# A graph network of four layers on one core: 4752 meetings in place of 4896 in layer 2's list

## The chip, the cores and the metric

The kernel runs on one core of one Trainium2 chip. The core has five engines with queues of their own: TensorE (PE, with its weight loads as PEld), VectorE (DVE), ScalarE (ACT), GpSimd (POOL) and SyncE (SP), and sixteen DMA engines that they share. The metric is the device time of one execution in microseconds (us), lower is better.

## The reference

A feature matrix x of 6250 nodes by 128 features goes through four layers of a graph network over 206250 edges. Each layer normalises x, applies a ReLU, computes a message sum over the edges, and adds the result to x. Layer 2, which the change touches, averages the features of a node's neighbours:

```python
edge_index = jnp.stack([src, dst])
...
h = jnp.maximum(_layernorm(x, axis=-1), 0.0)
x = x + _L2_gnn_ref(h, edge_index, L2_gnn_Wl, L2_gnn_bl, L2_gnn_Wr, L2_gnn_br)
...
tgt = edge_index[0]
nbr = edge_index[1]
agg_sum = jax.ops.segment_sum(x[nbr], tgt, num_segments=n)
deg = jax.ops.segment_sum(jnp.ones((edge_index.shape[1],), x.dtype), tgt, num_segments=n)
agg = agg_sum / jnp.maximum(deg, 1.0)[:, None]
out = jax.nn.relu(x @ Wl + bl + agg @ Wr + br)
norm = jnp.linalg.norm(out, axis=1, keepdims=True) + 1e-06
return out / norm
```

## The kernel before

The nodes are cut into NB = 49 blocks of 128. The edges have been sorted on the chip, by the block of their source and within it by their destination, and laid out in NTX = 1792 tiles of up to 128 edges, two tiles to a pair, in which every pair belongs to one source block. Some tiles hold no edge at all: the second of a block's last pair, where that is so, and those that no block needs.

Layer 2 sums messages without fetching a row per edge. A **meeting** is a tile together with one destination block in which the tile has edges. For each meeting TensorE multiplies two one-hot matrices (which source row, which destination row an edge has) into a 128x128 matrix of edge counts (the loop's line L2055, "build"), ScalarE copies that from PSUM (L2044), and TensorE multiplies it with the features of the destination block, in three bf16 parts (L2066, "apply"). VectorE makes the one-hot matrices (L2082), adds the three parts (L2102) and adds the sum to the source block's rows (L2106).

The stages around it follow each other, each a block of its own with a barrier behind it: l1_finish, l2_lists, l2_nodes, l2_edges, l2_finish, then layer 3 (l3_nodes, l3_edges, l3_finish).

l2_lists makes the list of meetings on the chip, since it depends on the input. `count` is the number of meetings of each tile: the last destination block less the first, plus one. The sums of `count` give each tile the number `at` of its first meeting, with every source block's meetings rounded up to groups of IG = 16. POOL scatters (tile number, block numbers) to these places of `starts` in DRAM, in 14 indirect writes of 128 rows (L1848). The list is read back (L1825), spread over all NJ = 40 x 128 slots by running maxima, and 40 indirect reads of 128 slots each (L1852) fetch the edge numbers of the tile of each slot. VectorE subtracts the block's first number from them in four groups of ten (L1970), and TensorE and ScalarE turn them into `ends_of`, from which the loop makes its one-hot matrices.

l2_edges loops over the list. The number of trips is fixed when the program is built: NMEET // (R * U) with R = 3 and U = 16, so 48 meetings per trip, on PE, ACT and DVE alike. NMEET has to be enough for any input, which an assertion at the top states. A slot behind the last meeting is worked through as any other.

`ch.link(x)` issues x on VectorE and then has VectorE wait until x has ended. An instruction that is issued without it lets the next one start.

Of the kernel before, what the change touches and what calls it, by code (L numbers as in the profile page):

```python
# [7 lines left out]
ALU = mybir.AluOpType  # L8
# [5 lines left out]
P = 128  # L14
# [28 lines left out]
FENCE = -2.0 ** 126  # L43
BY_PAIR = 2 * P + 1
IG = 16
NMEET = 4896
JR = 40
NJ = JR * P
TPP = NTX // P
XW = D + 2  # L50
assert NMEET % (3 * IG) == 0 and NMEET >= NTX + (NB - 1) * NB + (IG - 1) * NB and NJ >= NMEET + 2 * IG and NTX % P == 0 and QC * 2 == TPP
LN_EPS = 1e-5
assert (P * ET - E) <= HALF * P and NH % 2 == 0 and NPX % P == 0 and ET * P >= E + 2 * P
BLOCK_RANGE = "block numbers are clamped to 0..NB-1 where they are made"
# [50 lines left out]
def bc(ap, shape):  # L105
    return ap.broadcast_to(shape)
# [6 lines left out]
def gnn_kernel(nc, ins, out):  # L113
    es = ExitStack()
    sb = lambda shape, dt=F32: es.enter_context(nc.sbuf_tensor(fresh("buf"), shape, dt))
    dram = lambda name, shape, dt=F32: nc.dram_tensor(name, shape, dt).ap()

    rows = dram("edge_rows_by_src", (P * NTR, ROW))
    listed = dram("records_by_dst", (P * ET, 4), I32)
    ordered = dram("edges_by_dst", (P * ET, D))  # L120
    qtab = dram("pair_table", (4, NPX), I32)
    lists = dram("lists_by_dst", (P, 3 * NTX), I32)
    by_loc = dram("records_by_loc", (P * ET, 4), I32)
    no_by_loc = dram("edge_numbers_by_loc", (P * ET, 1), I32)
    loc_rows = dram("loc_rows_by_dst", (NPX, 2 * P), BF16)
    fences = dram("fences_by_dst", (NPX, BY_PAIR))
    table = dram("node_rows", (NP, W))
    table1 = dram("node_rows_ln", (NP, D))
    loc_by_src = dram("loc_rows_by_src", (NPX, 2 * P), BF16)
    running3 = dram("running_weighted_sums", (P, NPAIR + 1, W + HEADS))  # L130
    last_pairs_b = dram("last_pair_by_dst", (1, NB), I32)
    last_pairs = dram("last_pair_by_src", (1, NB), I32)
    running = dram("running_sums", (P, NPAIR + 1, D))
    tile_rows = dram("tile_rows_by_src", (NTX, 2 * P))
    starts = dram("first_meetings", (NJ, 2))
    meet_rows = dram("blocks_of_meetings", (2, NJ), I32)

    with es:
        x_sb = sb([P, NB, D])
        iota = sb([P, P])  # L140
        ident = sb([P, P])
        ones = sb([P, P])
        idx = sb([P, NTX], I32)
        loc = sb([P, NTX])
        blk_a = sb([1, NPX], I32)
        blk_b = sb([1, NPX], I32)
        a_src = sb([P, NB, 1])
        tab = sb([P, NB, W])
        a_parts = tab[:].bitcast(BF16)[:, :, 2 * (D + 2):2 * (D + 2) + 3]
        c = dict(iota=iota, ident=ident, ones=ones, idx=idx, loc=loc, tab=tab, x=x_sb, table=table)  # L150

        constants_phase(nc, ins, c)
        with nc.sbuf_tensor([1, NPX], I32) as runs, nc.sbuf_tensor([1, 1], I32) as unsorted:
            with nc.sbuf_tensor([P, 3, ET], I32) as ends:
                l0_nodes(nc, c, ins, a_src, a_parts, ends)
                rank_phase(nc, c, ins, ends, blk_a, blk_b, last_pairs, last_pairs_b, runs, unsorted, rows, listed, by_loc, no_by_loc, ordered, qtab)
            spread_phase(nc, ins, c, blk_b, runs, unsorted, rows, listed, ordered, qtab, lists, loc_rows, fences)

        with nc.sbuf_tensor([P, NB, W], F32) as agg:
            c["agg"] = agg  # L160
            l0_edges(nc, c, ins, blk_a, a_parts, rows)
            l0_finish(nc, c)
        with nc.sbuf_tensor([P, NB, 3, D], BF16) as tab3, nc.sbuf_tensor([P, NPX], F32) as keep:
            l1_nodes(nc, c, ins, qtab[0:1, :], table1, tab3, keep, loc_by_src)
            l1_edges(nc, c, ins, blk_a, table1, rows, tab3, keep, loc_by_src, running)
        with nc.sbuf_tensor([P, NB, W], F32) as agg:
            c["agg"] = agg
            l1_finish(nc, c, ins, table1, running, last_pairs)
            with nc.sbuf_tensor([P, 2, NJ], BF16) as ends_of, nc.sbuf_tensor([1, NJ], I32) as dst_blk, nc.sbuf_tensor([1, NJ // IG], I32) as src_blk:
                l2_lists(nc, c, qtab, tile_rows, starts, meet_rows, ends_of, dst_blk, src_blk)  # L170
                with nc.sbuf_tensor([P, NB, 3, XW], BF16) as parts:
                    l2_nodes(nc, c, parts)
                    l2_edges(nc, c, ends_of, dst_blk, src_blk, parts)
            l2_finish(nc, c, ins)

        with nc.sbuf_tensor([P, NB, 2 * HEADS], F32) as seg:
            with nc.sbuf_tensor([P, NTX], F32) as final, nc.sbuf_tensor([P, NPX], F32) as fence, nc.sbuf_tensor([P, NPX, HEADS], F32) as adst:
                load_order_by_dst(nc, qtab, lists, idx, loc, final, fence[:])
                l3_nodes(nc, c, ins, seg, adst, qtab[1:2, :])
                l3_edges(nc, c, adst, final, fence[:], loc_rows, fences, running3)  # L180
            l3_finish(nc, c, ins, seg, running3, last_pairs_b)
        store_phase(nc, x_sb, out)
# [1602 lines left out]
def l2_lists(nc, c, qtab, tile_rows, starts, meet_rows, ends_of, dst_blk, src_blk):  # L1785
# [9 lines left out]
    with es:  # L1795
# [5 lines left out]
        of_blk, weighed, per_blk, run = sb([P, QC, NB]), sb([P, QC, NB]), sb([P, NB]), sb([P, TPP])  # L1801
        groups_i, groups, total, begun, delta, lift = sb([P, NB], I32), sb([P, NB]), sb([P, NB]), sb([P, NB]), sb([P, NB]), sb([P, QC])
        first, at, values = sb([P, TPP]), sb([P, TPP], I32), sb([P, TPP, 2])
        st, marks, most, tot, carry, final = sb([JR, P, 2]), sb([JR, 3, P]), sb([JR, 3, P]), sb([JR, 3]), sb([3, JR + 1]), sb([JR, 3, P])
        key, src_b, dst_b, dst_at, turn, blocks, src_of = sb([JR, P], I32), sb([JR, P], I32), sb([JR, P], I32), sb([JR, P]), sb([JR, 2, P]), sb([JR, P], I32), sb([JR, P // IG], I32)
        tile_of, lift_of = sb([P, JR], I32), sb([P, JR])
# [9 lines left out]
        with nc.Block() as block:  # L1816
            @block.sync
            def _(sp):
                sp.dma_start(blki[:], qtab[0:1, :].rearrange("o (p q) -> (o p) q", p=P)).then_inc(blk_in, 16)
                sp.wait_ge(zeroed, 1)  # L1820
                sp.dma_start(starts.rearrange("(a b) w -> a (b w)", a=JR), zero_rows[:]).then_inc(rows_out, 16)
                sp.wait_ge(kept, QC)
                sp.dma_start(tile_rows.rearrange("(p r) k -> p (r k)", p=P), rows[:].rearrange("p r k -> p (r k)")).then_inc(rows_out, 16)
                sp.wait_ge(scattered, 16 * TPP)
                sp.dma_start(st[:], starts.rearrange("(a b) w -> a b w", a=JR)).then_inc(starts_in, 16)  # L1825
                sp.wait_ge(listed, 1)
                sp.dma_start(meet_rows[0:1, :].rearrange("o (a b) -> (o a) b", a=JR), blocks[:]).then_inc(listed_out, 16)
                sp.dma_start(meet_rows[1:2, 0:NJ // IG].rearrange("o (a b) -> (o a) b", a=JR), src_of[:]).then_inc(listed_out, 16)
                sp.wait_ge(listed_out, 32)
                sp.dma_start(dst_blk[:].rearrange("o (a b) -> o a b", a=16), meet_rows[0:1, :].rearrange("o (a b) -> o a b", a=16)).then_inc(listed_in, 16)  # L1830
                sp.dma_start(src_blk[:].rearrange("o (a b) -> o a b", a=16), meet_rows[1:2, 0:NJ // IG].rearrange("o (a b) -> o a b", a=16)).then_inc(listed_in, 16)
                sp.wait_ge(listed_in, 32)

            @block.gpsimd
            def _(pool):
                nc.gpsimd.memset(zero_rows[:], 0.0).then_inc(zeroed, 1)
                nc.gpsimd.iota(bno[:], [[1, NB]], base=0, channel_multiplier=0, allow_small_or_imprecise_dtypes=True)
                nc.gpsimd.iota(tno[:], [[1, TPP]], base=1, channel_multiplier=TPP, allow_small_or_imprecise_dtypes=True)
                nc.gpsimd.iota(jno[:], [[1, P]], base=1, channel_multiplier=P, allow_small_or_imprecise_dtypes=True)
                nc.gpsimd.memset(zeros[:], 0.0)  # L1840
                nc.gpsimd.memset(below[:], 0.0).then_inc(consts, 1)
# [55 lines left out]
            def _(dve):  # L1897
# [13 lines left out]
                ch.link(nc.vector.tensor_reduce(edge_blk[:, 1, :], masked, AX.X, ALU.max))  # L1911
                ch.link(nc.vector.tensor_scalar(flat(edge_blk[:]), flat(edge_blk[:]), 7, None, ALU.logical_shift_right))
                ch.link(nc.vector.tensor_tensor(count[:], edge_blk[:, 1, :], edge_blk[:, 0, :], ALU.subtract))
                ch.link(nc.vector.tensor_scalar(count[:], count[:], 0.0, 1.0, ALU.max, ALU.add))
                ch.link(nc.vector.tensor_tensor(pair_count[:].unsqueeze(2), by_pair(count[:])[:, :, 0:1], by_pair(count[:])[:, :, 1:2], ALU.add))
                ch.link(nc.vector.tensor_tensor(weighed[:], of_blk[:], bc(pair_count[:].unsqueeze(2), [P, QC, NB]), ALU.mult))
                ch.link(nc.vector.tensor_reduce(per_blk[:], weighed[:].rearrange("p q b -> p b q"), AX.X, ALU.add))
# [14 lines left out]
                nc.vector.tensor_reduce(lift[:], weighed[:], AX.X, ALU.add)  # L1932
                ch.link(nc.vector.tensor_tensor(first[:], run[:], count[:], ALU.subtract))
                ch.link(nc.vector.tensor_tensor(first[:], first[:], bc(psB[:, NB:NB + 1], [P, TPP]), ALU.add))
                nc.vector.tensor_tensor(by_pair(at[:]), by_pair(first[:]), bc(lift[:].unsqueeze(2), [P, QC, 2]), ALU.add)
                nc.vector.tensor_copy(values[:, :, 0:1], tno[:].unsqueeze(2))
                ch.link(nc.vector.scalar_tensor_tensor(by_pair(count[:]), bc(blkf[:].unsqueeze(2), [P, QC, 2]), float(P), by_pair(edge_blk[:, 0, :]), ALU.mult, ALU.add))
                ch.link(nc.vector.tensor_scalar(values[:, :, 1:2], count[:].unsqueeze(2), 1.0, None, ALU.add))
# [736 lines left out]
```

## Time and profile before

| | us |
|---|---|
| median of 3 timed runs | 11844.06 |
| lowest, highest | 11843.0, 11853.68 |
| span of the profiled execution, first to last instruction | 10283.7 |
| time of the profiled execution beside its span | not given |
| PE busy in the span | 6978.8 (68%) |
| DVE busy | 6132.2 (60%) |
| POOL busy | 5216.0 (51%) |
| ACT busy | 2692.4 (26%) |

The rows further down come from one profiled execution. Times in them count from the start of its span. The granted clock is a share of TensorE's full speed, 1.00 for 2.4 GHz and 0.50 for 1.2 GHz. Busy time says how long an engine had an instruction under way, not whether anything waited for it; the waits and the timeline tell that.

### The profile page before, as it was taken

How to read it: one execution, taken by the hardware profiler on the slowest of the kernel's cores; microseconds unless marked ns; L12 is line 12 of the kernel's file. 1: busy time of each engine (PE TensorE's matmuls, PEld its weight loads, DVE VectorE, ACT ScalarE, POOL GpSimd, SP SyncE). 2: the span in 40 equal slices, each digit the busy share in tenths (PEclk: the TensorE clock that was granted, in tenths of full speed). 3: DMA queues.
4: the chain of work that ended last, by engine and by line, in shares of the span. 5: the costliest groups of instructions: out<-in, count | busy, mean ns of one | idle time of the engine just before them, and what ended most of it. 6: DMA issues, size and time to landing. Idle time of an engine off the chain costs nothing. (4 is left out here: it accounts for less than half of the span.)

```text
span 10283.7 us, 161996 instructions
## 1 busy us (share of the span) xinstructions
PE 6978.8 (68%) x46439; PEld 5971.3 (58%) x46440; DVE 6132.2 (60%) x14585; ACT 2692.4 (26%) x4442; POOL 5216.0 (51%) x5267
## 2 busy tenths in 40 slices
PE   3543334443377757778877763999984888888885
PEld 2243333333377655666666652666654888888885
DVE  8832222222277776666666654777776666666665
ACT  5022222222255562222222212444441000000000
POOL 0067777777500007777777752000003777777773
PEclk7766666666688878999999986999996666666665
DMA  4055454545544435555555571000002333333335
GB/s 167 13 154 156 157 157 156 157 155 158 154 122 121 120 97 158 148 149 152 152 154 152 155 124 54 0 0 0 0 1 64 104 103 106 106 104 103 104 108 82
DMA packets 1150548, 1137.43 MB, mean 111 GB/s; under 512 B 239363, under 2 KB 959825, under 8 KB 1150117
## 3 DMA queue, kind: packets, MB, share of 16 engines
q1 hardware_dynamic: 948422, 666.82, 23.0%
q0 software_dynamic: 195904, 465.66, 16.7%
q10 hardware_dynamic: 6048, 2.84, 0.1%
q8 instruction: 84, 1.38, 0.1%
q14 instruction: 90, 0.74, 0.0%
HBM read 731.30 MB, written 403.51 MB: 110 GB/s over the span
## 5 line engine op out<-in xcount | busy, mean ns | idle before, releaser
L1051 POOL DMA_INDIRECT buf<-node_rows,buf x1728 | 1745.0, 1010 | 527.5 <-issue 526.3
L1563 POOL DMA_INDIRECT buf<-node_rows_ln,buf x1728 | 1715.5, 993 | 563.4 <-issue 498.0
L717 POOL DMA_INDIRECT edge_rows_by_src<-buf x1728 | 1692.6, 980 | 550.8 <-issue 526.1
L1081 PE MATMUL psum<-buf 128*128 128x128 f32 x1728 | 368.9, 369 | 1306.2 <-DVE buf L1044 1306.2
L1081 PEld LDWEIGHTS psum<-buf 128*128 128x128 f32 x1728 | 300.0, 197 | 1326.6 <-issue 1326.6
L2066 PE MATMUL psum<-parts,buf 128*128 x4896 | 917.2, 329 | 99.5 <-DVE buf L2102 44.8
L809 DVE COPY buf<-buf 128x32 int32<-128x32 int32 x108 | 19.9, 185 | 1469.5 <-DMA buf<-records_by_dst 1469.3
L2044 ACT CAST buf<-psum 128x1024 bf16<-128x1024 f32 x612 | 619.2, 1012 | 693.0 <-PE psum L2055 693.0
L2082 DVE TENSOR_TENSOR buf<-buf,ends_of 128x2048 bf16<-128x2048 bf16 x616 | 727.0, 1222 | 111.5 <-issue 111.5
L2447 PE MATMUL psum<-buf 128*128 128x5 f32 x3456 | 747.9, 354 | 49.3 <-ACT buf L2424 49.3
L2447 PEld LDWEIGHTS psum<-buf 128*128 128x128 f32 x3456 | 738.3, 329 | 63.3 <-ACT buf L2424 63.3
L2217 POOL IOTA buf<- 49x1 f32 x1 | 0.1, 126 | 1458.6 <-POOLq L844 1458.6
L2066 PEld LDWEIGHTS psum<-parts,buf 128*128 128x128 bf16 x4896 | 471.9, 96 | 411.2 <-issue 204.1
L1674 DVE TENSOR_TENSOR buf<-buf 128x512 f32<-128x512 f32 x432 | 298.5, 691 | 656.7 <-DMA buf<-node_rows_ln,buf 631.4
L1207 PE MATMUL psum<-buf 128*128 128x129 f32 x3456 | 551.6, 324 | 199.3 <-DVE buf L1290 187.4
L2455 PE MATMUL psum<-buf 128*128 128x132 f32 x3456 | 652.1, 373 | 24.7 <-DVE buf L2539 24.7
L1578 ACT ACTIVATE buf<-psum 128x512 f32<-128x512 f32 x432 | 257.9, 597 | 1550.9 <-PE psum L1613 1542.1
L2455 PEld LDWEIGHTS psum<-buf 128*128 128x128 f32 x3456 | 637.0, 284 | 26.6 <-issue 26.6
L1609 PE MATMUL psum<-buf 128*128 128x128 f32 x1728 | 287.1, 292 | 525.2 <-DVE buf L1674 524.3
L1207 PEld LDWEIGHTS psum<-buf 128*128 128x128 f32 x3456 | 514.3, 233 | 208.9 <-DVE buf L1290 192.2
L1625 PEld LDWEIGHTS psum<-buf 128*128 128x128 f32 x3456 | 495.1, 206 | 239.1 <-issue 239.1
L736 ACT COPY buf<-psum 128x512 f32<-128x512 f32 x432 | 253.6, 587 | 1411.4 <-PE psum L1081 1410.3
(431 smaller groups left out, 14202.6 us busy)
## 6 DMA issues: line engine op xcount, KB each, us to landing
buf<-edge_rows_by_src SPq DMA_DIRECT2D x114, 1056.0 KB
buf<-edge_rows_by_src SPq DMA_DIRECT2D x110, 1024.0 KB
buf<-in_edge_attr SPq DMA_DIRECT2D x864, 128.0 KB
running_weighted_sums<-buf SPq DMA_DIRECT2D x108, 544.0 KB, 3.5
buf<-loc_rows_by_src SPq DMA_DIRECT2D x110, 512.0 KB, 5.1
buf<-loc_rows_by_dst SPq DMA_DIRECT2D x110, 512.0 KB, 4.6
running_sums<-buf SPq DMA_DIRECT2D x108, 512.0 KB
edge_rows_by_src<-buf SPq DMA_DIRECT2D x139, 260.0 KB, 2.8
```

Source lines behind the costliest of these rows:

```text
L717: nc.gpsimd.indirect_dma_start(rows, bass.IndirectOffsetOnAxis(ap=at[:, h, t:t + 1], axis=0), st[:, h, t, :], None).then_inc(scattered[h], 16)
L1051: nc.gpsimd.indirect_dma_start(rows[:, t, 0:used], None, table, bass.IndirectOffsetOnAxis(ap=stage[:, t:t + 1], axis=0)).then_inc(sem, 16)
L1081: last = nc.tensor.transpose(psT[:, sg % 2, t * P:(t + 1) * P], oh[:, 4 * sg + t, :], c["ident"][:])
L1207: last = nc.tensor.matmul(psA[:, half, q // 3, (q % 3) * W:(q % 3) * W + D + 1], oh[:, t // 2, :, t % 2], rows[:, s, t, 0:D + 1], start=(k ...
L1563: nc.gpsimd.indirect_dma_start(xn[:, j, t, :], None, table1, bass.IndirectOffsetOnAxis(ap=stage[:, j // 4, at:at + 1], axis=0)).then_inc(g ...
L1625: last = nc.tensor.matmul(psT[:, (j + 1) % 2, t * P:(t + 1) * P], hS[:, (j + 1) % 2, t * P:(t + 1) * P], w2[:], start=True, stop=True)
L1674: nc.vector.tensor_tensor(ea[:, g4], ea[:, g4], xn[:, g4], ALU.add).then_inc(partial, 1)
L2044: nc.scalar.copy(meets[:, h % 2].rearrange("p a k -> p (a k)"), psM[:, h % 2].rearrange("p a k -> p (a k)")).then_inc(moved, 1)
L2066: last = nc.tensor.matmul(psO[:, h // 2, 0:3 * XW], meets[:, h % 2, k, :], parts[:, bass.ds(blocks[k], 1), :, :].rearrange("p b w d -> p ( ...
L2082: last = nc.vector.tensor_tensor(to[:, b], bc(iota[:].unsqueeze(1), [P, U // 2, P, 2]), bc(ends_of[:, w, at].rearrange("p (a t) -> p a t", ...
L2447: last = nc.tensor.matmul(psS[:, q, :], oh[:, s, 2 * q + k, :], sel[:, b, 2 * q + k, :], start=(k == 0), stop=(k == 1))
L2455: last = nc.tensor.matmul(sums(q), oh[:, h, 2 * q + k, :], rows[:, h, 2 * q + k, :], start=(k == 0), stop=(k == 1))
```

## The change

A tile without an edge gets no meeting. `count` is now max(last - first + 1, 0), which is 0 for such a tile, where it was max(last - first, 0) + 1. The scatter still writes one row for every tile; the row of a tile with count 0 must not fall on the place of the tile behind it, so it goes to a row of its own behind the list: `aside` is NJ + the tile's number where the count is 0, and 0 elsewhere, and `at` is the larger of the meeting's number and `aside`. `starts` in DRAM is longer by NTX rows for it, and what clears it and reads it back names the first NJ rows. The bound on the number of meetings no longer counts all NTX tiles but the tiles that can hold an edge, so NMEET is 4752.

```diff
-NMEET = 4896
+NMEET = 4752
...
-assert NMEET % (3 * IG) == 0 and NMEET >= NTX + (NB - 1) * NB + (IG - 1) * NB and NJ >= NMEET + 2 * IG and NTX % P == 0 and QC * 2 == TPP
+assert NMEET % (3 * IG) == 0 and NMEET >= (E + NB * (P - 1)) // P + (NB - 1) * NB + (IG - 1) * NB and NJ >= NMEET + 2 * IG and NTX % P == 0 and QC * 2 == TPP
...
-    starts = dram("first_meetings", (NJ, 2))
+    starts = dram("first_meetings", (NJ + NTX, 2))
...
+        sno, aside = sb([P, TPP]), sb([P, TPP])
...
-                sp.dma_start(starts.rearrange("(a b) w -> a (b w)", a=JR), zero_rows[:]).then_inc(rows_out, 16)
+                sp.dma_start(starts[0:NJ, :].rearrange("(a b) w -> a (b w)", a=JR), zero_rows[:]).then_inc(rows_out, 16)
...
-                sp.dma_start(st[:], starts.rearrange("(a b) w -> a b w", a=JR)).then_inc(starts_in, 16)
+                sp.dma_start(st[:], starts[0:NJ, :].rearrange("(a b) w -> a b w", a=JR)).then_inc(starts_in, 16)
...
+                nc.gpsimd.iota(sno[:], [[1, TPP]], base=NJ, channel_multiplier=TPP, allow_small_or_imprecise_dtypes=True)
...
-                ch.link(nc.vector.tensor_scalar(count[:], count[:], 0.0, 1.0, ALU.max, ALU.add))
+                ch.link(nc.vector.tensor_scalar(count[:], count[:], 1.0, 0.0, ALU.add, ALU.max))
+                ch.link(nc.vector.scalar_tensor_tensor(aside[:], count[:], 0.0, sno[:], ALU.is_equal, ALU.mult))
...
-                nc.vector.tensor_tensor(by_pair(at[:]), by_pair(first[:]), bc(lift[:].unsqueeze(2), [P, QC, 2]), ALU.add)
+                ch.link(nc.vector.tensor_tensor(by_pair(first[:]), by_pair(first[:]), bc(lift[:].unsqueeze(2), [P, QC, 2]), ALU.add))
+                nc.vector.tensor_tensor(at[:], first[:], aside[:], ALU.max)
```

VectorE's queue where l2_lists makes `count`, before (L1914 writes `count`, L1915 adds it up by pairs; sem_301 is the semaphore of `ch`, on which a linked instruction's successor waits):

```order
L1913 TENSOR_TENSOR buf<-buf 128x14 [waits sem_301]
L1914 TENSOR_SCALAR buf<-buf 128x14 [waits sem_301]
L1915 TENSOR_TENSOR buf<-buf 128x7 [waits sem_301]
L1916 TENSOR_TENSOR buf<-buf 128x343 [waits sem_301]
L1917 TENSOR_REDUCE buf<-buf 128x49 [waits sem_301]
```

and now (lines are those of the changed file):

```order
L1915 TENSOR_TENSOR buf<-buf 128x14 [waits sem_301]
L1916 TENSOR_SCALAR buf<-buf 128x14 [waits sem_301]
L1917 SCALAR_TENSOR_TENSOR buf<-buf 128x14 [waits sem_301]
L1918 TENSOR_TENSOR buf<-buf 128x7 [waits sem_301]
L1919 TENSOR_TENSOR buf<-buf 128x343 [waits sem_301]
L1920 TENSOR_REDUCE buf<-buf 128x49 [waits sem_301]
```

The row L1917 of the changed kernel, which writes `aside`, stands in the chain between `count` and its sum by pairs. Further on in the same queue, where `at` is written (L1935 before), before:

```order
L1934 TENSOR_TENSOR buf<-buf,psum 128x14 [waits sem_301]
L1935 TENSOR_TENSOR buf<-buf 128x14 [waits sem_301]
L1936 COPY buf<-buf 128x14
L1937 SCALAR_TENSOR_TENSOR buf<-buf 128x14
L1938 TENSOR_SCALAR buf<-buf 128x14 [waits sem_301]
```

and now:

```order
L1937 TENSOR_TENSOR buf<-buf,psum 128x14 [waits sem_301]
L1938 TENSOR_TENSOR buf<-buf 128x14 [waits sem_301]
L1939 TENSOR_TENSOR buf<-buf 128x14 [waits sem_301]
L1940 COPY buf<-buf 128x14
L1941 SCALAR_TENSOR_TENSOR buf<-buf 128x14
L1942 TENSOR_SCALAR buf<-buf 128x14 [waits sem_301]
```

L1938 now writes the meeting's number to `first`, and L1939 waits for it and writes `at`. On POOL one more iota of 128x14 stands among the constants; PE, ACT and SP have the same rows as before, and the trip count of the three loops is a constant in them.

## Rows read from the trace of the kernel before

**Rows 1.** The page: its first line.

```profile
span 10283.7 us, 161996 instructions
```

**Rows 2.** Stretches: length, busy us of PE, PEld, DVE, ACT, POOL (xinstructions), clock, DMA share, GB/s.

```profile
6227.00:6337.00 110.00, 26.53 (x116) 20.83 (x116) 23.11 (x57) 16.33 (x28) 54.31 (x61) 0.56 0.22 66
...
6384.00:7690.00 1306.00, 1203.14 (x9800) 794.79 (x9800) 975.69 (x1228) 619.25 (x612) 0.00 (x0) 1.00 0.00 0
...
7939.00:10210.00 2271.00, 1976.78 (x10612) 1937.57 (x10611) 1540.91 (x4470) 150.72 (x947) 1689.80 (x1673) 0.63 0.40 102
```

**Rows 3.** Groups by line in layer 2's loop: busy us, mean ns | idle before, releaser.

```profile
L2066 PE MATMUL psum<-parts,buf 128*128 x4896 | 917.2, 329 | 99.5 <-DVE buf L2102 44.8 <-issue 18.7 <-ACT buf L2044 0.4
...
L2055 PE MATMUL psum<-buf 128*128 128x128 bf16 x4904 | 381.8, 219 | 51.2 <-DVE buf L2082 51.2
...
L2102 DVE TENSOR_REDUCE buf<-psum 128x130 f32<-128x390 f32 x306 | 172.6, 564 | 157.2 <-PE psum L2066 145.2
```

**Rows 4.** PE's timeline at two places of the loop, and the stretch between.

```profile
6400.33 0.63 PE L2055 MATMUL psum<-buf 128*128 128x128 bf16 x8
...
7675.84 0.63 PE L2055 MATMUL psum<-buf 128*128 128x128 bf16 x8
...
6400.30:7675.80 1275.50, 1177.74 (x9601) 777.90 (x9600) 952.45 (x1200) 607.20 (x600) 0.00 (x0) 1.00 0.00 0
```

**Rows 5.** Waits in the loop, 6400 to 7676 us: total us, times, longest us.

```profile
DVE buf L2102 <- PE psum L2066: 141.4, 201, 0.8
DVE buf L2082 <- issue: 110.4, 100, 1.1
...
PE psum L2066 <- DVE buf L2102: 44.4, 100, 0.5
```

**Rows 6.** Timeline of l2_lists, 6227 to 6248 us: start us, us.

```profile
6227.58 0.99 POOL L1839 IOTA buf<- 40x128 f32 x1
...
6234.89 2.03 DVE L1909 SCALAR_TENSOR_TENSOR buf<-buf 128x1792 f32<-128x1792 f32 x1 [4.82 <-ACT buf L1858]
...
6239.51 0.17 DVE L1914 TENSOR_SCALAR buf<-buf 128x14 f32<-128x14 f32 x1
6239.71 0.17 DVE L1915 TENSOR_TENSOR buf<-buf 128x7 f32<-128x7 f32 x1
...
6245.92 0.17 DVE L1935 TENSOR_TENSOR buf<-buf 128x14 int32<-128x14 f32 x1
6246.01 0.17 DVE L1936 COPY buf<-buf 128x14 f32<-128x14 f32 x1
...
6247.33 1.02 POOL L1848 DMA_INDIRECT first_meetings<-buf  x1 [18.09 <-DVEq L1939]
```

**Rows 7.** Timeline of l2_lists, the last two groups of gathers.

```profile
6311.47 0.95 POOL L1852 DMA_INDIRECT buf<-tile_rows_by_src,buf  x1 [0.30 <-issue]
...
6314.12 1.49 DVE L1970 TENSOR_TENSOR buf<-buf 128x1280 f32<-128x1280 f32 x1 [11.27 <-DMA buf<-tile_rows_by_src,buf]
...
6324.22 0.94 POOL L1852 DMA_INDIRECT buf<-tile_rows_by_src,buf  x1 [0.30 <-issue]
6328.48 1.49 DVE L1970 TENSOR_TENSOR buf<-buf 128x1280 f32<-128x1280 f32 x1 [12.87 <-DMA buf<-tile_rows_by_src,buf]
```

**Rows 8.** Layer 3's loop: its stores of pieces (ns min/median/max, starts); POOL's own waits.

```profile
L2379 SPq DMA_DIRECT2D running_weighted_sums<-buf x108: 353/358/373, 7939.0 to 10210.0; - x108
...
POOL buf L1051 <- issue: 509.8, 1673, 0.3
```

**Rows 9.** DMA queues: the page's; 6410 to 7680 us; 8000 to 10000 us.

```profile
q8 instruction: 84, 1.38, 0.1%
...
DMA packets 0, 0.00 MB, mean 0 GB/s; under 512 B 0, under 2 KB 0, under 8 KB 0
...
q0 software_dynamic: 48672, 102.89, 22.0%
q1 hardware_dynamic: 31160, 105.87, 15.9%
```

## The prediction

> **What bounds the kernel now.** The page's first line gives the profiled execution as a span of 10283.7 us [rows 1]; it gives no other time for it. The three timed runs have a median of 11844.06 us, so 1560.4 us of the timed figure lie outside the span or come from something that the profiled execution did not have. I read the views in this order: the stretches by stage, the instruction groups by line of layer 2's loop, that loop's timeline and waits, then the timeline of the stage that makes the list, and last the stage behind it.
>
> The stretches [rows 2] show that the program is a row of stages one after another, each closed by a barrier. The stretch 6384 to 7690 us is layer 2's loop over meetings: TensorE (PE) is busy for 1203.14 of 1306 us, nothing runs on GpSimd (POOL), and no DMA moves. Nothing of the next stage runs beside it, so whatever the loop loses in length, the whole program loses.
>
> How long is a trip? Groups of the loop [rows 3]: 4896 matmuls that apply a meeting, 4904 that build one (the 8 extra are the one group that is built ahead of the loop), 306 reductions. 4896 meetings over 48 per trip are 102 trips. Two starts of the same place in a trip stand 100 trips apart, at 6400.33 and 7675.84 us [rows 4]; the window between them holds 9601 matmuls by the third row there, one hundred trips of 96 (48 that build, 48 that apply) and one that touches the edge. A trip takes (7675.84 - 6400.33) / 100 = 12.755 us. The granted clock in that window is 1.00, the 2.4 GHz level, so a trip that goes is a trip at full clock, and there is no slow part of the loop from which the last three might be cheaper or dearer.
>
> What sets the 12.755 us is mostly TensorE's own work: 1177.74 us busy in 1275.5. Its waits are small: 44.4 us for VectorE's (DVE) reduction, once per trip, while VectorE waits 141.4 us for TensorE [rows 5]. None of these is changed inside a trip, and the price of a trip as a whole contains them all, the loop's branch included.
>
> **The change part by part.**
>
> *Fewer trips.* NMEET sets the trip count of the three loops in l2_edges (PE, ACT, DVE) and nothing else on the chip: 4896/48 = 102 trips become 4752/48 = 99. Three trips at 12.755 us: **-38.3 us**. The loop body's rows are the same on every engine before and after. What the loop costs at its start and its end, outside the trips, stays once each. The room that the list is written into stays 40 x 128 slots, so the 40 gathers, the transposes and the loads of the block lists keep their number and sizes.
>
> *One more VectorE instruction for `aside`.* It sits in the dependent chain with a wait on its own end: 128x14, as the row before it, L1914, whose successor L1915 starts 0.20 us later [rows 6]. **+0.2 us.** The rewritten L1914 (add, then max, in place of max, then add) is the same instruction with other constants: 0.
>
> *`at` in two steps.* Before, L1935 wrote `at` and the next row started 0.09 us behind it, with no wait between. Now the sum is written with a wait (0.20 us by the same rows), and a further 128x14 instruction follows and overlaps its successor as L1935 did. **+0.2 us.** These 0.4 us lie on the path: POOL waits 18.09 us for this chain before its first scatter (the row at 6247.33), and the scatters, the reload of the list and all the rest queue behind it.
>
> *One more iota on POOL.* It comes before the constants that VectorE waits for at L1905. The iota beside it takes 0.99 us (L1839) [rows 6], so it delays that wait by 0.99 us at most. VectorE then waits 4.82 us for ScalarE at L1909 anyway [rows 6]; that wait covers it. 0; if the cover were gone, up to 1 us.
>
> *Scatters.* Still 14 indirect writes of 128 rows, paced by POOL. Tiles without an edge now write to rows behind the list in place of rows in it. Which row is written changes no count and no size: 0. Nothing reads the rows behind, and the loads and the clearing of `starts` name the same 40 x 128 rows.
>
> *Gathers at the list's tail.* With fewer meetings in the list, up to about 144 more of its 5120 slots lie behind the last meeting and all name the same last tile, which is about one gather of 40 more. The trace hints that such gathers are dear: the third group's wait ends at 6314.12, 1.70 us after POOL was done with that group's tenth gather (6311.47 + 0.95), the last group's at 6328.48, 3.32 us after its tenth (6324.22 + 0.94) [rows 7]. So the tail costs 1.6 us now, over the several gathers that lie in it. One more: between 0 and 1.6 us; I take **+0.3**, the share of one gather among about five.
>
> *What is moved.* l2_nodes, l2_finish and layer 3 start 37.6 us earlier, each behind a barrier, with no transfer that began before it and is still under way; so nothing that they wait for is late. Layer 3's loop writes its pieces from 7939.0 to 10210.0 us, 107 intervals of 21.2 us [rows 8]. There POOL has 1689.80 us busy [rows 2] and 509.8 us between its own gathers [rows 8], together 2199.6 of 2271 us: the gathers' issue paces it, not TensorE's clock (0.63 there). So a shift of the loops against the steps of the clock should change nothing.
>
> Sum: -38.3 + 0.2 + 0.2 + 0 + 0.3 = **-37.6 us** against the span of 10283.7, giving 10246.1. What lies outside the span is unknown to the trace and is taken as a fixed 1560.4 us, so the median goes from 11844.06 to **11806.5 us**, 0.32% less. The measurement of this kernel tells about 0.2%, or 23.7 us, from no change: the three runs lie 10.7 us apart.
>
> **Where a rule of the skill speaks against it.** The two VectorE instructions and the iota push all code behind them, the loops of layers 2 and 3 among it, to other places in the instruction stream. The trace: in the 1270 us of layer 2's loop no DMA packet moves at all, and in 2000 us of layer 3's only the queues q0 and q1 do, the instruction queue (q8 on the page) not at all [rows 9]; both loops run from code that is already there. The Trainium skill, "Runtime: NRT & Kernel Launch", section "Instruction fetch mechanics", says that code comes in pages, that an engine holds only two of them, and that a taken branch to a page which is not held costs a fetch. By that rule a body that came to touch one page more would fetch on every trip; as the trace stands the sum is -37.6 us, and with such a fetch it would have the other sign, as the rival below prices it from rows.
>
> **The rivals.**
>
> *A. The cut is real, but layer 3 gives back part of it (no change that can be measured).* For it: the loops start at another moment, and the granted clock of 0.63 in layer 3 [rows 2] lies between TensorE's two levels, so it changes between them. Against it: POOL paces that stage. To end within 0.2%, 13.9 of the 37.6 us must come back, 0.13 us on each of 108 pieces. Time about 11825 us. Chance 0.08.
>
> *B. A loop pays a stall at each branch back, since its code lies otherwise (slower).* The nearest row for a stall that is an engine's own at the branch back is VectorE's at L2082: 110.4 us in 100 trips, 1.1 us each [rows 5]. VectorE has room for it; TensorE in this loop has not. One such stall more for TensorE would cost 99 x 1.1 = 109 us, so 11844 - 38 + 109 = 11915 us. It decides from 0.38 us per trip on (37.6/99) that nothing is won, and from 0.62 us that the kernel is slower by over 0.2%. In layer 3, with 27 trips of four pieces, the same 1.1 us would be only 30 us, which gives 11836: no change. Against it: no instruction packet in either loop, and a shift of one to three instructions seldom crosses anything. Chance 0.05.
>
> *C. The timed executions are longer throughout, not by a fixed amount.* Then a trip costs 11844.06/10283.7 = 1.152 times as much in them, and the saving is 43.3 us: 11800.7. For it only the size of the unexplained 1560.4 us. Chance 0.12, counted as faster.
>
> *D. The change does nothing, because the work is bounded by the list and not by NMEET.* Excluded by the counts: 4896 applying matmuls [rows 3] are exactly NMEET, so empty slots are paid in full. Chance under 0.01.
>
> **How the numbers follow.** Forecast 0.75, C 0.12, A 0.08, B 0.05. Faster 0.87, same 0.08, slower 0.05. Around the forecast the unknown terms give -0.7 to +2.3 us, and medians of three runs move by some 5 us each way; from below C reaches to 11800.7 less 5, from above A's 11825. Range 11795 to 11826.
>
> **What would show it.** In the changed kernel's profile: 4752 and 4760 matmuls at the two lines; 12.75 us per trip; a loop stretch of 1306 - 38.3 = 1267.7 us; the list stage within 1 us of its 110 us, with the new rows at 0.17 us each; layer 3 at 21.2 us per piece; a span near 10246. A longer trip would speak for B, longer pieces in layer 3 for A, and a span that is 38 us shorter beside a median that is 43 us shorter for C. The prediction is wrong if anything but the trip count moves by more than 14 us.

## The result, and the profile after

The changed kernel takes 11798.92 us (median of 14 runs, 11764.94 to 11840.26) beside 11845.78 us (14 runs, 11796.48 to 11914.85) of the kernel before. The ratio is 0.9958, 95% interval 0.9945 to 0.9971: 49.8 us less by the ratio (0.42%), with an interval from 34 to 65 us. The forecast was 37.6 us less and 11806.5 us, in a range of 11795 to 11826 us.

The page of the changed kernel, its first line and busy times:

```profile
span 11801.1 us, 161018 instructions
...
PE 7582.3 (64%) x46151; PEld 6384.6 (54%) x46152; DVE 6148.3 (52%) x14551; ACT 2636.9 (22%) x4424; POOL 5255.2 (45%) x5268
```

This span is 1517.4 us longer than the one in [rows 1], though the kernel does less. The execution profiled here took 11802.95 us, so only 1.85 us lie outside its span. The timed executions are long inside the span. The execution behind [rows 1 to 9] was a quick one: its span is over 1400 us shorter than any timed run of either kernel, and the first experiment shows that it is not the rule.

What the change does is read from the places that it touches. First layer 2's loop. The first row is the stretch around it (length, busy us of PE, PEld, DVE, ACT, POOL, clock, DMA share, GB/s) and the second the group of the applying matmuls. The next two are the same place of a trip, 96 trips apart. The last two give the applying matmuls before and now, with their durations in ns (min/median/max) and the first and the last start:

```profile
7404.00:8679.00 1275.00, 1169.90 (x9512) 771.26 (x9512) 952.57 (x1194) 601.22 (x594) 0.00 (x0) 1.00 0.00 0
...
L2070 PE MATMUL psum<-parts,buf 128*128 x4752 | 890.3, 329 | 95.9 <-DVE buf L2106 48.2
...
7438.59 0.64 PE L2059 MATMUL psum<-buf 128*128 128x128 bf16 x8
...
8664.50 0.63 PE L2059 MATMUL psum<-buf 128*128 128x128 bf16 x8
...
L2066 PE MATMUL psum<-parts,buf x4896: 326/328/533, 6388.4 to 7688.4; 128*128 x196
...
L2070 PE MATMUL psum<-parts,buf x4752: 326/328/533, 7413.9 to 8677.0; 128*128 x198
```

4752 applying matmuls, 99 trips; 9512 matmuls in the stretch against 9800 [rows 2], which is 3 x 96 fewer; the mean of an applying matmul is 329 ns as in [rows 3], the clock 1.00. A trip takes (8664.50 - 7438.59) / 96 = 12.770 us where it took 12.755 [rows 4]. From the first to the last applying matmul are 1263.1 us, and were 1300.0.

VectorE's timeline in the list stage, where [rows 6] stood:

```profile
7255.12 2.03 DVE L1911 SCALAR_TENSOR_TENSOR buf<-buf 128x1792 f32<-128x1792 f32 x1 [4.73 <-ACT buf L1860]
...
7259.74 0.17 DVE L1916 TENSOR_SCALAR buf<-buf 128x14 f32<-128x14 f32 x1
7259.95 0.17 DVE L1917 SCALAR_TENSOR_TENSOR buf<-buf 128x14 f32<-128x14 f32 x1
7260.15 0.17 DVE L1918 TENSOR_TENSOR buf<-buf 128x7 f32<-128x7 f32 x1
...
7266.37 0.17 DVE L1938 TENSOR_TENSOR buf<-buf 128x14 f32<-128x14 f32 x1
7266.58 0.17 DVE L1939 TENSOR_TENSOR buf<-buf 128x14 int32<-128x14 f32 x1
7266.67 0.17 DVE L1940 COPY buf<-buf 128x14 f32<-128x14 f32 x1
```

L1916 to L1918 take 0.41 us where L1914 to L1915 took 0.20, and L1938 to L1940 0.30 us where L1935 to L1936 took 0.09: 0.2 us each. The wait for ScalarE at L1911 still covers the added iota: 4.73 us, where it was 4.82.

The end of the list stage, the last gather of the third and of the fourth group on POOL and VectorE's wait for each, where [rows 7] stood:

```profile
7332.37 0.94 POOL L1854 DMA_INDIRECT buf<-tile_rows_by_src,buf  x1 [0.30 <-issue]
...
7335.13 1.49 DVE L1974 TENSOR_TENSOR buf<-buf 128x1280 f32<-128x1280 f32 x1 [11.40 <-DMA buf<-tile_rows_by_src,buf]
...
7345.27 0.95 POOL L1854 DMA_INDIRECT buf<-tile_rows_by_src,buf  x1 [0.30 <-issue]
...
7350.88 1.49 DVE L1974 TENSOR_TENSOR buf<-buf 128x1280 f32<-128x1280 f32 x1 [14.25 <-DMA buf<-tile_rows_by_src,buf]
```

From the end of the last gather on POOL (7346.22) to the end of the wait are 4.66 us; it was 3.32. For the third group it is 1.82 us, and was 1.70.

Where are the 1517 us? The stretches from the first to the last gather or store of the three loops that gather rows from DRAM, in the changed kernel: the spread by source (stores at L717), layer 1's edges (L1563), layer 3's edges (the stores of pieces).

```profile
542.80:3260.90 2718.10, 993.44 (x5164) 926.59 (x5164) 614.21 (x3202) 481.66 (x870) 1695.59 (x1727) 0.64 0.41 128
4370.70:7159.90 2789.20, 2022.98 (x11928) 1585.41 (x11929) 1507.72 (x2980) 525.70 (x854) 1764.34 (x1728) 0.82 0.46 121
8966.60:11727.20 2760.60, 2237.84 (x10621) 2112.33 (x10621) 1538.34 (x4469) 149.78 (x947) 1662.73 (x1659) 0.57 0.34 84
```

and in the first profile of before two of them (layer 3's is the last of [rows 2], 2271.00 us):

```profile
545.00:2762.70 2217.70, 874.05 (x5164) 798.96 (x5163) 599.92 (x3196) 494.94 (x870) 1691.65 (x1727) 0.67 0.50 157
3867.20:6143.50 2276.30, 1768.67 (x11944) 1452.94 (x11945) 1477.97 (x2988) 550.28 (x856) 1714.20 (x1727) 0.92 0.57 149
```

500.4, 512.9 and 489.6 us more, together 1502.9 us, with the same instructions but for a few records. The spans differ by 1517.4 us, although the change takes some 37 out of layer 2's loop, so about 50 us more lie elsewhere, 39 of them between layer 2's loop and layer 3's first store (250.6 us in the first profile of before, 289.6 here). The granted clock is lower too: 0.64 against 0.67, 0.82 against 0.92, and 0.57 against 0.63 [rows 2]. None of the three loops is touched by the change. Whether they are always so long is the first question for the experiments.

### The profile page after: what moved, and what is told of

Same layout as the page of the kernel before. It is cut to its first block and busy times, and to the rows that moved or that the text cites. A ratio compares the mean times of both kernels' runs of the same rounds, so it can differ in the third digit from the quotient of the medians.

```text
span 11801.1 us, 161018 instructions
## 1 busy us (share of the span) xinstructions
PE 7582.3 (64%) x46151; PEld 6384.6 (54%) x46152; DVE 6148.3 (52%) x14551; ACT 2636.9 (22%) x4424; POOL 5255.2 (45%) x5268
## 5 line engine op out<-in xcount | busy, mean ns | idle before, releaser
L1563 POOL DMA_INDIRECT buf<-node_rows_ln,buf x1728 | 1765.2, 1022 | 1026.1 <-DVE buf L1690 542.2
L717 POOL DMA_INDIRECT edge_rows_by_src<-buf x1728 | 1696.6, 982 | 1047.5 <-ACT buf L727 528.7
L761 PE MATMUL psum<-buf 128*128 x3456 | 715.5, 373 | 1701.5 <-ACT buf L736 1350.0
L761 PEld LDWEIGHTS psum<-buf 128*128 128x128 f32 x3456 | 646.8, 279 | 1758.2 <-issue 1757.5
L2459 PE MATMUL psum<-buf 128*128 128x132 f32 x3456 | 872.2, 412 | 366.1 <-issue 353.6
L2459 PEld LDWEIGHTS psum<-buf 128*128 128x128 f32 x3456 | 761.2, 309 | 451.5 <-issue 450.2
L2070 PE MATMUL psum<-parts,buf 128*128 x4752 | 890.3, 329 | 95.9 <-DVE buf L2106 48.2
L1688 DVE TENSOR_TENSOR buf<-psum,buf 128x512 f32<-128x512 f32 x432 | 298.3, 690 | 979.0 <-remote 613.4
L2451 PEld LDWEIGHTS psum<-buf 128*128 128x128 f32 x3456 | 743.3, 331 | 97.8 <-ACT buf L2428 50.7
L1620 PE MATMUL psum<-buf 128*128 128x512 f32 x864 | 556.0, 731 | 248.6 <-ACT buf L1581 227.9
L1625 PEld LDWEIGHTS psum<-buf 128*128 128x128 f32 x3456 | 545.2, 225 | 270.1 <-issue 269.9
L727 ACT COPY buf<-psum 128x520 f32<-128x520 f32 x432 | 248.5, 595 | 1795.3 <-remote 1448.1
L1207 PEld LDWEIGHTS psum<-buf 128*128 128x128 f32 x3456 | 518.4, 235 | 209.8 <-DVE buf L1290 192.6
L2473 PEld LDWEIGHTS psum<-buf 128*128 128x128 f32 x3456 | 608.6, 275 | 41.7 <-issue 37.2
```

Source lines behind the costliest of these rows:

```text
L717: nc.gpsimd.indirect_dma_start(rows, bass.IndirectOffsetOnAxis(ap=at[:, h, t:t + 1], axis=0), st[:, h, t, :], None).then_inc(scattered[h], 16)
L761: last = nc.tensor.matmul(psX[:, g % 2, t // 2, (t % 2) * WT:(t % 2 + 1) * WT], ohT[:, g % 2, t * P:(t + 1) * P], flat(tab[:, bass.ds(bloc ...
L1207: last = nc.tensor.matmul(psA[:, half, q // 3, (q % 3) * W:(q % 3) * W + D + 1], oh[:, t // 2, :, t % 2], rows[:, s, t, 0:D + 1], start=(k ...
L1563: nc.gpsimd.indirect_dma_start(xn[:, j, t, :], None, table1, bass.IndirectOffsetOnAxis(ap=stage[:, j // 4, at:at + 1], axis=0)).then_inc(g ...
L1620: nc.tensor.matmul(psH[:, 0], w1[:], sT[:, j % 2], start=True, stop=True).then_inc(h_ps, 1)
L2070: last = nc.tensor.matmul(psO[:, h // 2, 0:3 * XW], meets[:, h % 2, k, :], parts[:, bass.ds(blocks[k], 1), :, :].rearrange("p b w d -> p ( ...
```

## The experiments

The theory is that three trips at 12.755 us are all that matters, and that what was measured beyond 38 us is scatter of the gather loops between executions. Rival 2 is a gain of the changed list itself, rival 3 an effect of where code or DRAM tensors lie, and C of the prediction a price per trip that is 1.152 times as high in timed executions. Four kernels ran together on one chip, beside 29 runs of the kernel before with a median of 11856.89 us.

**The kernel before, once more.** No edit.

> The kernel before, unchanged. It asks two things: how far a kernel differs from itself here, and where the 1517 us lie between the profiled execution of before (span 10283.7 us) and the changed kernel's (11801.1 us), which 37.6 us of work cannot explain. Theory 1 (executions of this program differ, whatever the list does): time 11845 us within 15, ratio to the kernel before 1.000 within 0.0015, and a profile whose span is near 11843 with the three gather loops (stores of layer 3's pieces, for one) 25 to 26 us per piece and layer 2's loop still 12.755 us per trip. Rival (the change itself slowed the gather loops and something else hid it): the profile of before has again 21.2 us per piece and a span near 10284.

Measured: 11869.24 us, ratio 1.0008 (0.9996 to 1.0019). The span is 11868.9 us. Its stretches of the three gather loops, then of layer 2's loop, and the applying matmuls:

```profile
543.20:3257.30 2714.10, 999.26 (x5156) 933.78 (x5156) 613.01 (x3192) 479.43 (x870) 1690.90 (x1727) 0.64 0.41 129
4366.90:7164.70 2797.80, 2034.72 (x11934) 1594.54 (x11934) 1503.15 (x2980) 525.30 (x854) 1765.01 (x1727) 0.81 0.46 121
9010.50:11795.20 2784.70, 2237.26 (x10621) 2104.98 (x10621) 1538.46 (x4470) 150.09 (x947) 1654.37 (x1659) 0.57 0.34 83
7411.00:8725.00 1314.00, 1202.96 (x9800) 794.55 (x9800) 982.40 (x1232) 619.25 (x612) 0.00 (x0) 1.00 0.00 0
...
L2066 PE MATMUL psum<-parts,buf x4896: 326/328/530, 7421.2 to 8721.4; 128*128 x196
```

The unchanged kernel has the long gather loops too: 8296.6 us in the three, against 6765.0 in the first profile (2217.7 + 2276.3 + 2271.0). So 1531.6 of the 1585.2 us between the two spans of one and the same kernel lie there, and the change has no part in it. Layer 2's loop does not take part: its applying matmuls start from 7421.2 to 8721.4 us, 1300.2 us, as against 1300.0 us (6388.4 to 7688.4) in the first profile.

**The changed list with the old number of trips.**

```diff
-NMEET = 4752
+NMEET = 4896
```

> The changed list, with NMEET back at 4896: 102 trips, and all the new instructions. Theory 1 (only the three trips matter): 11846 us, ratio to before 1.000 within 0.0015, and in the profile the chain of the list stage 0.4 us longer, its last gathers up to 2 us later. Rival 2 (the changed list itself gains some 9 us, which is why 47 us were measured where the trips give 38): 11836, ratio 0.9992. Rival 3 (code or DRAM places matter): anything beyond 0.2% either way.

Measured: 11861.0 us, ratio 1.0002 (0.999 to 1.0013). The interval runs from 12 us less to 15 us more, so the changed list, with VectorE's code two instructions and POOL's one instruction further on, shows no effect in the timing. Rival 3, an effect beyond 0.2% either way, is excluded. A gain of 9 us (0.9992) is at the edge of what this interval allows, not excluded. In its profile the last gathers end late, as in the changed kernel: 4.28 us after POOL was done (7335.29 to 7339.57). The last row below gives the applying matmuls:

```profile
7334.34 0.95 POOL L1854 DMA_INDIRECT buf<-tile_rows_by_src,buf  x1 [0.30 <-issue]
...
7339.57 1.49 DVE L1974 TENSOR_TENSOR buf<-buf 128x1280 f32<-128x1280 f32 x1 [13.87 <-DMA buf<-tile_rows_by_src,buf]
...
L2070 PE MATMUL psum<-parts,buf x4896: 326/328/533, 7402.2 to 8704.1; 128*128 x196
```

**The old list with the new number of trips.**

```diff
-NMEET = 4896
+NMEET = 4752
...
-assert NMEET % (3 * IG) == 0 and NMEET >= NTX + (NB - 1) * NB + (IG - 1) * NB and NJ >= NMEET + 2 * IG and NTX % P == 0 and QC * 2 == TPP
+assert NMEET % (3 * IG) == 0 and NJ >= NMEET + 2 * IG and NTX % P == 0 and QC * 2 == TPP
```

> The list of before, with NMEET at 4752: 99 trips, no new instruction. Theory 1: 11845.8 less 38.3, so 11807.5 us, ratio 0.9968, the same as the changed kernel within the noise. Rival 2: 11807 here and 9 us more than the changed kernel. Rival 3: as before, 11845.

Measured: 11826.51 us, ratio 0.9973 (0.9962 to 0.9984), which is 32 us less than before (19 to 45). The 38.3 us lie inside. The expected 11807.5 us was worked out from 11845.8; on the 11856.89 of these runs the same ratio gives 11819. With the old list the last gathers end 3.38 us after POOL was done, as in the first profile of before. Applying matmuls start over 1262.3 us, 37.9 us less than in the kernel before once more:

```profile
7333.37 0.95 POOL L1852 DMA_INDIRECT buf<-tile_rows_by_src,buf  x1 [0.30 <-issue]
...
7337.70 1.49 DVE L1970 TENSOR_TENSOR buf<-buf 128x1280 f32<-128x1280 f32 x1 [12.96 <-DMA buf<-tile_rows_by_src,buf]
...
L2066 PE MATMUL psum<-parts,buf x4752: 326/328/533, 7401.9 to 8664.2; 128*128 x198
```

**Half the list.** NMEET is 2400, 52 trips fewer than before.

```diff
-NMEET = 4752
+NMEET = 2400
```

> The changed kernel with NMEET at 2400: 50 trips, so that the meetings behind the first 2400 are left out and layer 2 sums only part of its edges. It measures the price of a trip in timed executions with 17 times the dose. Theory 1 (12.755 us per trip there too): 52 trips less than before, 663 us, so 11182 us, ratio 0.944. Rival C of the prediction (everything is 1.152 times as long in timed executions): 14.69 us per trip, 764 us, 11082 us, ratio 0.9355.

Measured: 11200.25 us, ratio 0.9444 (0.942 to 0.9468): 659 us less on 11856.89, with an interval from 631 to 688. Per trip that is 12.7 us (12.1 to 13.2). A price of 14.69 us would have taken 764 us and lies outside, so C falls. In the profile the loop's applying matmuls start over 637.3 us (7418.7 to 8056.0), so 52 trips took 662.9 us out of the 1300.2, 12.75 us each:

```profile
L2070 PE MATMUL psum<-parts,buf x2400: 326/328/533, 7418.7 to 8056.0; 128*128 x185
```

**94 trips.** NMEET is 4512 in the changed kernel. It ran on its own, with a kernel before that took 12047.02 us there (9 runs).

```diff
-NMEET = 4752
+NMEET = 4512
```

> The changed kernel with NMEET at 4512, 94 trips: 8 fewer than before, 5 fewer than the changed kernel. No meeting of this input is left out; for another input some could be, so it isn't a version to keep. It is a dose between the changed kernel's 3 trips and the 52 of the run with half the list, and says what a trip count that follows the list would be worth. Theory 1 (12.755 us per trip, the rest noise): 102.0 us under the kernel before, less some 2 us for the list's stage, so ratio 0.9915, and in the profile layer 2's loop 1199 us from its first to its last applying matmul. Rival 2 (the changed list has a gain of its own of some 9 us): ratio 0.9907. A price of 14.69 us per trip: ratio 0.9901.

Measured: 11949.38 us, ratio 0.9913 (0.9899 to 0.9927): 104.8 us less (88 to 122). The sum of 100 us holds, and so does nearly every rival, for a change of 8 trips does not part 102 from 118 us well. The loop took 1198.0 us in the profile (7506.6 to 8704.6), the expected 1199. The three gather loops took 2755.0, 2840.0 and 2882.2 us there, 8477.2 together, which is 181 us more than in the kernel before once more (8296.6). The kernel before was 190 us slower in these runs than in the others; where in it that lies was not traced.

## Why the prediction was right

**The trips: right, and they are all of it.** Predicted -38.3 us. Loop by loop the profiles say -37.1 (1300.2 to 1263.1 us, from the kernel before once more to the changed one), -37.9 (old list) and -38.8 (changed list, 1301.9 to 1263.1). They differ by 1.7 us at most. The two trip prices, 12.770 and 12.755 us, differ by as much: 0.015 us per trip is 1.5 us over 99 trips. In both pairs the loop is the longer one with the changed list (by 1.7 and 0.8 us); whether that is more than scatter is open. That empty slots are paid in full, and that nothing beside the loop hides them, is what the half list shows with 17 times as many trips taken out.

**The instructions in the list stage: right.** 0.2 + 0.2 us, as the rows above show, and nothing for the iota, whose cover was there. From VectorE's first instruction of the stage to the end of its last wait it took 103.5 us against 101.4, so the stage grew by 2.2 us in all, with the next term. The other runs agree: 101.6 us twice with the old list, 103.1 to 104.2 with the changed one. The prediction's sign, a stage within 1 us of what it was, was missed by that.

**The gathers at the tail: the right mechanism, sized too small.** I took 0.3 us from a range of 0 to 1.6. With the changed list the runs give 4.66 (changed kernel), 4.28 (list only), 4.49 (half the list, 7351.57 to 7356.06) and 4.68 us (94 trips, 7439.82 to 7444.50). With the old list they give 3.32, 3.31 and 3.38. That is 0.9 to 1.4 us more, whatever the number of trips, while the third group stays at 1.7 to 1.9 us in all seven profiles. What I had mis-sized is the number of slots. I had counted 144 more behind the last meeting, the fall of NMEET. But NMEET is a bound; what moves is the real end of the list. Counted from the reference's own input (seed 0), 153 of the 1792 tiles hold no edge, and with the rounding to groups of 16 the list ended at slot 4752 before and ends at 4480 now. So 272 slots more lie behind it, and the tail is 5.0 gathers of 128 where it was 2.9. An estimate from these: the last group's excess of 1.6 us before, over 2.9 gathers, is 0.56 us each, and 2.1 gathers more make 1.2 us. The same count says that the run with the old list and 99 trips (4752 slots) and the one with 94 (4512) left no meeting out.

**Layer 3 unmoved: right in effect, by a reason that did not hold.** I had argued that the issue of the gathers on POOL fills the loop, 2199.6 of 2271 us, so that shifts could not matter. In the later profiles, which are as long as the timed executions, a piece takes 2760.6 / 107 = 25.8 us, not 21.2, and POOL is busy for only 1662.73 of 2760.6 us. So POOL does not fill the piece there; the last section shows what the trace has of it. No give-back shows all the same. In the profiles the loop's first to last store takes 2784.7 us in the kernel before once more, 2790.1 with 99 trips and the old list, 2787.9 with half the list, 2771.0 with the changed list alone and 2760.6 in the changed kernel. That scatter of some 15 us each way is too wide by itself to exclude the 14 us of A. The timed runs do that: the changed kernel saves at least 34 us, and half the list saves 12.7 us per trip although layer 3 starts 663 us earlier.

**What lies outside the span: right as a term, wrong as a place.** I had carried 1560.4 us as a fixed amount outside the span. They lie inside, in three gather loops that the first profile showed quick, and 1.85 us lie outside. For the sum it made no difference, since they are in no stage that the change touches. The prediction had no row for that, so here it was lucky. C, the same amount spread over everything, had a chance of 0.12. By the change's own time it could not be told from the forecast: the measured 11798.92 us is nearer to C's 11800.7 than to 11806.5. Half the list refutes it.

**The size: 47 to 50 us measured, 37.6 predicted.** What the profiles measured, -37.1 to -38.8 in the loop and +2.2 in the list stage, makes -35 to -37. The interval of 34 to 65 us contains it. The two halves apart give 1.0002 and 0.9973, whose product of 0.9975 is weaker than 0.9958, though the intervals are too wide to call that a difference; nothing in them adds 10 us. In profiles the scatter is plain: from the kernel before once more to the changed kernel the span falls by 67.8 us, of which layer 2's loop is 37.1, while the gather loops, which have the same instructions, are 28.7 us shorter (8267.9 against 8296.6); in the run with only the list changed they took 8255.8 us. That the 10 us of the timings are such scatter too is the reading that remains; it is not shown.

A (a give-back in layer 3) and B (a stall at a loop's branch back) did not come. For B: no DMA packet moves in layer 2's loop of the changed kernel, as in [rows 9], and the trip is 0.015 us longer, where 0.38 would have cancelled the gain. The instruction queues are still in layer 3's loop too (9100 to 11500 us). B was also priced for the wrong engine: the change adds nothing to TensorE's instructions, only to those of VectorE, which had room for such a stall, and of POOL, which has none in layer 2's loop. So these runs do not test what moved code would do to TensorE.

Of the signs that the prediction named, the matmul counts, the trip and the rows of 0.17 us came true. The pieces at 21.2 us and the span near 10246 did not; the unchanged kernel misses them as well.

## What to carry to other kernels

A loop whose trip count is a bound for any input pays for its empty slots in full where no other stage's work lies beside it: trips times the price of one, read between two like places many trips apart, gave what the loop lost in the profiles to within 2 us. Before one execution's profile is used to say what paces a stage, its span should be held against the timed runs. Here a gap of 15% was no overhead outside; three stages ran otherwise, and the argument about the pace of one of them did not hold. A change far larger than the one in question (52 trips where it removes 3) prices a term that the change itself cannot part from scatter.

## What the hardware showed that was not expected

The kernel before ran its three gather loops in 6765.0 us in one profile and in 8296.6 us in the other, and the five variants took 8255.8 to 8477.2 us, with the same instructions in these loops. In layer 3's loop the long form looks like this. First waits of the changed kernel (total us, times, longest us), then PE and POOL in one piece:

```profile
DVE buf L2502 <- remote: 977.3, 102, 12.1
...
PEld psum L2459 <- issue: 450.2, 591, 3.8
...
PE psum L2459 <- issue: 353.6, 506, 2.4
...
POOL buf L1051 <- PE psum L2459: 130.8, 22, 8.2
```

```profile
9627.00 1.05 PE L2459 MATMUL psum<-buf 128*128 128x132 f32 x4 [0.73 <-issue]
...
9628.42 0.29 PEld L2459 LDWEIGHTS psum<-buf 128*128 128x128 f32 x1 [0.69 <-issue]
...
9629.13 0.82 PE L2459 MATMUL psum<-buf 128*128 128x132 f32 x3 [1.09 <-issue]
...
9630.55 0.38 PE L2459 MATMUL psum<-buf 128*128 128x132 f32 x1 [0.60 <-issue]
...
9631.95 2.80 PE L2459 MATMUL psum<-buf 128*128 128x132 f32 x12 [1.02 <-issue]
...
9635.53 0.95 POOL L1051 DMA_INDIRECT buf<-node_rows,buf  x1 [5.88 <-issue]
```

The matmuls of L2459 come in ones and small groups, with idle gaps of 0.6 to 1.1 us that are put down to the engine's own issue. Together TensorE's matmuls and weight loads of this line wait 803.8 us so; in the quick profile of before it was 26.6 us. TensorE is also busy for 261 us longer (2237.84 against 1976.78) at the lower granted clock, 0.57 against 0.63. VectorE waits 977.3 us at L2502 for something that the trace does not name ("remote"); in the quick profile the same line waited 37.2 us, all for TensorE. POOL's gathers pause for 5.88 us later in the same piece. DMA moves less in the long form, 84 GB/s against 102 [rows 2], so it is not more traffic that holds the engines. What does was not found, nor which of these is cause and which effect; whether the 512 KB load of loc rows beside the stall has to do with it was not tried.

Gathers at the list's tail, where many slots name one and the same row, landed later: with 272 more such slots the last group came 0.9 to 1.4 us later behind POOL, at equal numbers of gathers and bytes. That the repeated row is the reason fits these figures, but no run changed it alone.
